# A four-layer graph transformer on one core: weight splits moved on GpSimd in layer 1, four low parts summed by DMA in layer 2, and row loads given other slots in layer 3

## The chip, the core and the metric

The kernel runs on one core of one Trainium2 chip, as one launch. The metric is the device time of the launch in microseconds; the lower the better. The engines are TensorE (PE), VectorE (DVE), ScalarE (ACT), GpSimd (POOL) and the queue of SyncE (SP), which issues nearly all DMAs.

## The reference, cut to what matters

256 nodes with 768 features pass four layers. Each layer adds a graph part and a mixing part to the stream, both from its layer norm, and then a third part from the layer norm of that sum. The change touches the third part of layers 1 and 2 (layers count from 0) and the first two of layer 3:

```python
# layer 1, third part: hidden_states = layernorm(x); its own norm, g1, b1, then q, k, v of a softmax attention
# layer 2, third part
qkv = (x @ qkv_w + qkv_b).reshape(B, N, 3, H, HD)
q = _layernorm(q, q_norm_w, q_norm_b)      # per head, 64 wide
k = _layernorm(k, k_norm_w, k_norm_b)
attn = softmax((q * scale) @ k.T)
# layer 3, graph part (GAT, 12 heads) and mixing part
ft = hh @ W_fc.T; a1 = (ft * attn_l).sum(-1); a2 = (ft * attn_r).sum(-1)
e = leaky_relu(a1[src] + a2[dst])          # softmax over the edges of a node
qkv = x @ w_qkv + b_qkv
A = (q * SCALE) @ k.T; attn = (1 + A + A*A/2) / sum; out = attn @ v @ w_proj + b_proj
```

## The kernel before, in words

The stream X, its norm and all intermediate results stay in SBUF, in an arena of 21 units of 1536 floats a partition. Weights come from HBM as panels of 128 x 2304 floats (1152 KB) into a ring of seven; biases come as rows, broadcast to 128 x 768 (384 KB), into three slots: slots 0 and 1 are the halves of `row_pair`, slot 2 is `row2` (printed as `row`).

The program is a list of stages on lanes. A lane has its own PSUM banks, panel slots and row slots. Each stage writes generators for each engine (`t` for PE, `v` DVE, `a` ACT, `p` POOL, `s` and `l` for SP: rows, and panels). Where two lanes run beside each other (a graph lane and a mixing lane in layers 0 to 3), `side_by_side` merges them once, at build time, by the stages' planned `time`; where one lane stands alone the stages simply follow each other. At run time each engine executes its list strictly in order. SP too: a load whose slot is not free holds up every load behind it (`fetch`, L245 to L249: wait for the slot's last user, then `dma_start`).

**Projections in three passes.** For the query, key and value projections of the third parts, weights and input are split into a rounded high part and a low part, the rest. `PanelParts` does it for weights: ACT rounds a panel to `later_weight_high` (L289, one instruction of 2304 columns), POOL subtracts in six cuts of 384 columns to `later_weight_low` (L295), and the panel's slot is free after that. `VectorPanel` leaves the subtraction to DVE. PE then runs three matmuls per product (L354 to L356). High and low lie in buffer pairs (`SplitBuffers`): a pair is taken again when the matmuls of its last user are done. Layer 1 has three pairs, layers 2 and 3 have two (`last_buffers`); all of them lie over units of the arena.

**Layer 1** (segment main1): `mix1` ends by tiles; after each token tile `TileNorm.drained` takes its statistics on DVE, POOL raises to the power -0.5 (L831), and DVE normalises (L863). A second norm follows at once, then `TurnTiles`: PE transposes (L921), DVE and ACT apply g1 and b1 (L909, L911), ACT rounds (L937) and DVE takes the low part (L949). The split of the second query panel stands on POOL behind the four powers of the two norms, and that of the first key panel behind it.

**Layer 2** (segment main2): six panels P0 to P5 (two each for query, key, value) are split in that order. The query projection drains to DVE (L2879 adds the bias), then `HeadNorm` on DVE (L2639 to L2646) with one power on POOL in the middle (L736, 24 columns), then the key projection's drains, its `HeadNorm`, the value drains, and the drains of the transposes of q and k (L2875). Between the query and the key projection PE runs `KeepWarm(30)` (L2791), 30 bf16 matmuls whose result nobody reads. On POOL the order is P0, two powers, P1, P2, P3, the query's L736, P4, P5, the key's L736.

**Layer 3** (lanes graph3 and mix3): `HeadMatrices` (L2459) reads the two small matrices from row slot 0. `head_scores` on DVE (L3451, L3452) multiplies by the rows `attn_l` and `attn_r`, then `EdgeSoftmax` goes head by head over PE, ACT and DVE (L2315 to L2388). The mixing lane makes q, key and value, adds `l3_projb` to X on DVE (`biased3`, L3476), then `PolynomialAttention` (L2499 to L2547). Rows of mix3 all use slot 2.

## Time and profile before

| what | value |
|---|---|
| device time, median of 3 runs (lowest, highest) | 1602.64 us (1601.87, 1602.77) |
| device time of the profiled execution | 1601.39 us |
| its span in the profile | 1599.6 us |
| PE, DVE, ACT, POOL busy | 91%, 54%, 29%, 37% of the span |
| mean granted TensorE clock | 0.945 |
| HBM read | 167.25 MB |

The device time of the profiled execution is 1.8 us more than its span (start and end of the launch). Busy PE is not PE at its peak. A share of busy time is a mean over stages; what an edit is worth is read in its own stage, from the wait that ends last there. Times within rows are microseconds from the start of the span.

### The profile page before, as it was taken

To read this page: it belongs to the slowest core of one execution; us is meant where nothing else is said; L and a number is where in the kernel's file an instruction comes from. 1 tells how busy PE (TensorE), PEld (TensorE's weight loads), DVE (VectorE), ACT (ScalarE), POOL (GpSimd) and SP (SyncE) were. 2 spreads that over 40 slices of the span, in tenths; PEclk is the share of its full clock that TensorE was granted. 3 is DMA by queue.
4 is the path that set the end of the run, shared out by engine and by line. 5 is a ranking of instruction groups with operands and counts; after the bars stand their busy time and mean duration, and the time that the engine had idled before them with its cause. 6 is when DMAs were issued, how large, how long until landed. Compare 5 with 4: busy or idle time off the path is not lost.

```text
span 1599.6 us, 17148 instructions
## 1 busy us (share of the span) xinstructions
PE 1460.8 (91%) x6633; PEld 1077.3 (67%) x6633; DVE 865.2 (54%) x1475; ACT 470.4 (29%) x899; POOL 594.6 (37%) x367
## 2 busy tenths in 40 slices
PE   6998987999999999989999888899998989988998
PEld 3575654576778866779975758655666756655775
DVE  5542979993029999451345553563235673456214
ACT  1002654541027766234401012300212130342113
POOL 0000977780019899268900025300003930002243
PEclk9999998699999999979999688999998999999899
DMA  5334322323344337254404034014415111231400
...
DMA packets 30481, 181.74 MB, mean 114 GB/s; under 512 B 4656, under 2 KB 5168, under 8 KB 13752
## 3 DMA queue, kind: packets, MB, share of 16 engines
...
q14 instruction: 28, 0.23, 0.0%
HBM read 167.25 MB, written 0.79 MB: 105 GB/s over the span
## 4 chain that ended last, share of the span: by engine, by line
PE 71%; DVE 19%; issue 3%; POOL 2%; ACT 2%; DMA 2%; SPq 1%; DVEq 0%; ACTq 0%; POOLq 0%
PE bank L576 17%; PE bank L447 10%; PE bank L547 5%; PE bank L354 4%; DVE arena L1385 4%; PE bank L355 4%; PE bank L356 4%; PE bank L1302 3%; PE bank L633 3%; PE bank L3045 2%; DVE arena L1408 2%; PE bank L2191 1%; PE bank L1091 1%; PE bank L1988 1%; PE bank L2009 1%
## 5 line engine op out<-in xcount | busy, mean ns | idle before, releaser
L1367 POOL TENSOR_TENSOR arena<-arena 128x1536 f32<-128x1536 f32 (+1 forms) x96 | 323.5, 3394 | 220.5 <-ACT arena L1337 219.9
L576 PE MATMUL bank<-panel,arena 128*128 128x384 f32 x1008 | 346.2, 492 | 1.7 <-DVE arena L902 1.2
L576 PEld LDWEIGHTS bank<-panel,arena 128*128 128x128 f32 x1008 | 191.8, 192 | 120.8 <-issue 5.3
L447 PE MATMUL bank<-arena,panel 128*128 128x256 f32 x1044 | 252.4, 386 | 5.9 <-DMA panel<-in_panels 2.3
L295 POOL TENSOR_TENSOR later_weight_low<-panel,later_weight_high 128x384 fp32r<-128x384 f32 x102 | 108.2, 1094 | 374.1 <-ACT later_weight_high L289 374.0
L1337 ACT ACTIVATE arena<-bank 128x512 f32<-128x512 f32 x384 | 203.2, 601 | 138.5 <-PE bank L1302 80.5
L447 PEld LDWEIGHTS bank<-arena,panel 128*128 128x128 f32 x1044 | 200.2, 193 | 41.5 <-issue 3.4
L1385 DVE TENSOR_REDUCE arena<-arena 128x32 f32<-128x2048 f32 x96 | 219.5, 2286 | 4.4 <-POOL arena L1367 1.0
L1302 PE MATMUL bank<-gate_pairs,gate_stack 128*128 128x512 f32 x384 | 157.5, 503 | 22.8 <-ACT arena L1337 12.8
L295 POOL TENSOR_TENSOR weight_low<-panel,weight_high 128x384 fp32r<-128x384 f32 x96 | 100.8, 1086 | 51.9 <-ACT weight_high L289 51.9
L1302 PEld LDWEIGHTS bank<-gate_pairs,gate_stack 128*128 128x128 f32 x384 | 75.0, 199 | 61.4 <-ACT arena L1337 15.8
L2850 DVE COPY arena<-bank 128x384 f32<-128x384 f32 x52 | 28.8, 557 | 138.6 <-PE bank L576 111.3
L2896 ACT ACTIVATE arena<-bank,cols 128x256 f32<-128x256 f32 x57 | 26.9, 478 | 239.8 <-PE bank L3045 186.1
L1408 DVE TENSOR_TENSOR arena<-arena,bank 128x512 f32<-128x512 f32 (+1 forms) x96 | 71.9, 749 | 31.4 <-ACT arena L1337 30.3
L547 PE MATMUL bank<-panel,arena 128*128 128x384 f32 x240 | 80.2, 495 | 4.3 <-DVE arena L2547 2.4
L289 ACT ACTIVATE later_weight_high<-panel 128x2304 fp32r<-128x2304 f32 x18 | 38.3, 2126 | 135.5 <-PE bank L3523 45.3
L547 PEld LDWEIGHTS bank<-panel,arena 128*128 128x128 f32 x240 | 46.0, 193 | 37.6 <-DVE arena L2547 2.9
L2889 DVE TENSOR_TENSOR arena<-bank,arena 128x384 f32<-128x384 f32 x44 | 24.4, 554 | 82.4 <-PE bank L547 50.7
L633 PE MATMUL bank<-panel,arena 128*128 128x384 f32 x192 | 66.3, 493 | 0.6 <-ACT arena L2896 0.6
L2044 POOL TENSOR_TENSOR arena<-arena,small_m 128x512 f32<-128x512 f32 x36 | 37.3, 1041 | 59.6 <-DVE small_m L2031 40.1
L2055 ACT ACTIVATE arena<-bank,small_m 128x256 f32<-128x256 f32 x72 | 33.4, 470 | 81.6 <-DVE small_m L2026 70.4
L831 POOL TENSOR_TENSOR small_g<-small_g,exponents 128x1 f32<-128x1 f32 x18 | 10.0, 557 | 126.0 <-DVE small_g L853 126.0
...
## 6 DMA issues: line engine op xcount, KB each, us to landing
panel<-in_panels SPq DMA_DIRECT2D x128, 1152.0 KB, 7.0
...
```

What stands on the lines that cost most here:

```text
L295: ins = pool.tensor_tensor(self.low[:, cut], self.load.ap[:, cut], self.high[:, cut], ALU.subtract)
L354: pe.matmul(ps, still[0], moving[0], start=start, stop=False)
L355: pe.matmul(ps, still[0], moving[1], start=False, stop=False)
L447: mm = pe.matmul(ps, w[:, c, o * P:(o + 1) * P], x[:, c, :], start=start, stop=stop)
L547: mm = pe.matmul(tiles[t].ps[:, 0:COLS], x[:, c, t * P:(t + 1) * P], w[:, c, :], start=(c == 0), stop=(c == KC - 1))
L576: mm = pe.matmul(ps, x[:, c, t * P:(t + 1) * P], w[:, c, :], start=start, stop=stop)
L633: mm = pe.matmul(tile.ps[:, 0:COLS], self.x[:, c, t * P:(t + 1) * P], w[:, c, :], start=(c == 0), stop=(c == KC - 1))
L1302: pe.matmul(tile.ps, self.stacks[b % 2][:, h, c * P:(c + 1) * P], self.pairs[:, n * 512:(n + 1) * 512], start=True, stop=True).then_inc(*t ...
L1337: act.activation(z[:, n * NB // 2:(n + 1) * NB // 2, h * LH:(h + 1) * LH], tile.ps.rearrange("p (n l) -> p n l", l=LH), ACT.Tanh, scale=0. ...
L1367: pool.tensor_tensor(z, z, q, ALU.mult).then_inc(*self.multiplied[i].by)
L1385: dve.tensor_reduce(self.out[:, c, b * NB:(b + 1) * NB], z, AX.X, ALU.add).then_inc(*self.summed[i].by)
L1408: self.lane.step("V", dve, dve.tensor_tensor(z, z, q, ALU.mult))
```

## The change

There are three separate edits. In layer 1 the second query panel's subtraction moves on POOL to between the two powers of the first norm, and the first key panel's subtraction waits until the input's low part is complete; the buffer pairs change places so that the second query panel has a pair that is free early. In layer 2 the six panels take turns in three pairs instead of two; for P2 to P5 ACT writes the negated high part into the low buffer, and POOL issues a DMA that adds the panel to it; the fillers are gone. In layer 3 the two score rows take slots 1 and 2, mix3 takes slots 0 and 1, and `biased3` stands ahead of the key projection.

```diff
+class MovedPanel(SplitPanel):
+
+    def __init__(self, lane, k, panel, buffers):
+        self.load = lane.panel(k.panel[panel])
+        self.high, self.low, self.before = buffers.take(self)
+        self.high_ready, self.negated, self.used = lane.mark("A"), lane.mark("A"), None
+        self.load.freed = self.ready = buffers.moved(self.low)
+
+    def round(self, act):
+        super().round(act)
+        act.wait_ge(*self.high_ready.at)
+        act.activation(self.low, self.high, ACT.Copy, scale=-1.0).then_inc(*self.negated.by)
+
+    def subtract(self, pool):
+        pool.wait_ge(*self.negated.at)
+        pool.dma_start(self.low.bitcast(F32), self.load.ap, accum_op=ALU.add, max_dma_last_dim=4608).then_inc(
+            self.ready.sem, 16)
+
+
 class SplitBuffers:
...
-    def __init__(self, pairs):
+    def __init__(self, pairs, summed=()):
         self.pairs, self.last, self.n = pairs, [None] * len(pairs), 0
+        self.summed, self.sums = summed, [0] * len(pairs)
...
+    def moved(self, low):
+        i = (self.n - 1) % len(self.pairs)
+        self.sums[i] += 1
+        return Load(low, None, self.summed[i], self.sums[i], None)
+
...
-    def __init__(self, lane, k, panels, buffers, after=(), kind=SplitPanel):
+    def __init__(self, lane, k, panels, buffers, after=(), kind=SplitPanel, inside=False, then=()):
         super().__init__(lane)
-        self.after, self.kind = after, kind
+        self.after, self.kind, self.inside, self.then = after, kind, inside, then
         self.parts = [kind(lane, k, panel, buffers) for panel in panels]
...
+    def split(self, pool):
+        wait_all(pool, self.after)
+        for part in self.parts:
+            part.subtract(pool)
+
     def p(self, pool):
-        if self.kind is SplitPanel:
-            wait_all(pool, self.after)
-            for part in self.parts:
-                part.subtract(pool)
+        if self.kind is not VectorPanel and not self.inside:
+            wait_all(pool, self.then)
+            self.split(pool)
         yield 0.0
...
-    def __init__(self, lane, k, x, out, eps, small, producer=None, ready=None, tiles_apart=True, combine=None):
+    def __init__(self, lane, k, x, out, eps, small, producer=None, ready=None, tiles_apart=True, combine=None,
+                 between=None):
         super().__init__(lane)
...
             marks[t] = lane.mark("V")
-        self.rooted = [lane.mark("P") for _ in range(NT)]
+        first = lane.mark("P")
+        self.between = between() if between else None
+        self.rooted = [first, lane.mark("P")]
         self.done = self.normed[-1]
...
                 *self.rooted[t].by)
+            if t == 0 and self.between:
+                self.between.split(pool)
             yield self.time / NT
...
                            for i in range(2)]
-            later_buffers, last_buffers = SplitBuffers(later_pairs + [spare_pair]), SplitBuffers(later_pairs)
+            later_buffers, last_buffers = SplitBuffers([later_pairs[0], spare_pair, later_pairs[1]]), SplitBuffers(later_pairs)
+            moved_buffers = SplitBuffers(later_pairs + [spare_pair], [sem(f"low{i}_summed") for i in range(3)])
             later_high = rounded("later_input_high", UNIT)
...
             qkv1 = PanelParts(S, k, [PANELS["l1_wq"]], later_buffers, after=[codes.done, codes.done_too]).parts
-            hid = TileNorm(S, k, X, tok(3), 1e-5, small_g, producer=mix1)
+            second1 = lambda: PanelParts(S, k, [PANELS["l1_wq"] + 1], later_buffers, after=[codes.done, codes.done_too],
+                                         inside=True)
+            hid = TileNorm(S, k, X, tok(3), 1e-5, small_g, producer=mix1, between=second1)
+            qkv1 = qkv1 + hid.between.parts
             nrm = TileNorm(S, k, tok(3), tok(4), 1e-5, small_g, ready=hid.normed)
-            qkv1 = qkv1 + PanelParts(S, k, [PANELS["l1_wq"] + 1], later_buffers, after=[mix1.done]).parts
             KeepWarm(S, k, 26)
...
                            parts=later_parts, after=[mix1.done])
-            qkv1 = qkv1 + PanelParts(S, k, [PANELS["l1_wk"]], later_buffers).parts
+            qkv1 = qkv1 + PanelParts(S, k, [PANELS["l1_wk"]], later_buffers, after=[mix1.done], then=[nT.split]).parts
             q1 = LinearFeatures(S, k, [(PANELS["l1_wq"], later_parts)], KC, plus_col_scaled(k, fea(6), "l1_bq", DH ** -0.5), "V",
...
             segments.append((S,))
-            qkv2 = list(PanelParts(S, k, [PANELS["l2_qkv"]], last_buffers, after=[att.done]).parts)
+            qkv2 = list(PanelParts(S, k, [PANELS["l2_qkv"]], moved_buffers, after=[att.done]).parts)
             def second2():
-                qkv2.extend(PanelParts(S, k, [PANELS["l2_qkv"] + 1], last_buffers, after=[both.done]).parts)
+                qkv2.extend(PanelParts(S, k, [PANELS["l2_qkv"] + 1], moved_buffers, after=[both.done]).parts)
...
-            qkv2 = qkv2 + PanelParts(S, k, [PANELS["l2_qkv"] + i for i in (2, 3)], last_buffers).parts
+            qkv2 = qkv2 + PanelParts(S, k, [PANELS["l2_qkv"] + i for i in (2, 3)], moved_buffers, kind=MovedPanel).parts
...
                 if dst_ == 4:
-                    qkv2 = qkv2 + PanelParts(S, k, [PANELS["l2_qkv"] + i for i in (4, 5)], last_buffers).parts
-                    KeepWarm(S, k, 30)
+                    qkv2 = qkv2 + PanelParts(S, k, [PANELS["l2_qkv"] + i for i in (4, 5)], moved_buffers, kind=MovedPanel).parts
                 lin = LinearTokens(S, k, [(PANELS["l2_qkv"] + at, later_parts)], 2, plus_row(tok(dst_), r_),
...
             G = lane("graph3", (0, 1, 2, 3), (0, 1, 2), (0, 1))
-            M = lane("mix3", (4, 5, 6, 7), (3, 4, 5, 6), (2,))
+            M = lane("mix3", (4, 5, 6, 7), (3, 4, 5, 6), (0, 1))
             segments.append((G, M))
...
             ft = HeadMatrices(G, k, XNT, mats, (tok(3), tok(4)), after=[t3.done])
-            G.nrow = 1
-            al = row(G, "attn_l")
-            ar = row(G, "attn_r")
+            al, ar = [G.load(row_slots, i, rows[ROWS[name]:ROWS[name] + 1, :].to_broadcast([P, D]))
+                      for i, name in ((1, "attn_l"), (2, "attn_r"))]
...
                                after=[t3.done])
+            pb3 = row(M, "l3_projb")
+            biased3 = Vector(M, lambda dve, step: dve.tensor_tensor(
+                X, X, pb3.ap.unsqueeze(1).to_broadcast([P, NT, D]), ALU.add), rows=[pb3], after=[t3.done])
             key = LinearFeatures(M, k, [(PANELS["l3_qk"] + 2, XNT)], KC, act_col(k, fea(16), ACT.Identity, "l3_kb"), "A")
...
             vb3.freed = val.done
-            pb3 = row(M, "l3_projb")
-            biased3 = Vector(M, lambda dve, step: dve.tensor_tensor(
-                X, X, pb3.ap.unsqueeze(1).to_broadcast([P, NT, D]), ALU.add), rows=[pb3], after=[t3.done])
             poly = PolynomialAttention(M, k, fea(15), fea(16), tok(17), fea(18),
```

On POOL, in layer 1, these rows stood (the L831 rows are the powers of the two norms; L295 are cuts of a weight subtraction; first query panel, powers, second query panel, first key panel, first value panel):

```order
L295 TENSOR_TENSOR later_weight_low<-panel,later_weight_high 128x384 x5
L831 TENSOR_TENSOR small_g<-small_g,exponents 128x1 [waits main1_vector_done] x4
L295 TENSOR_TENSOR later_weight_low<-panel,later_weight_high 128x384 [waits main1_scalar_done,mix1_vector_drained]
L295 TENSOR_TENSOR later_weight_low<-panel,later_weight_high 128x384 x5
L295 TENSOR_TENSOR later_weight_low<-panel,later_weight_high 128x384 [waits main1_scalar_done]
L295 TENSOR_TENSOR later_weight_low<-panel,later_weight_high 128x384 x5
```

With the change the same place reads (L863 is the former L831):

```order
L295 TENSOR_TENSOR later_weight_low<-panel,later_weight_high 128x384 x5
L863 TENSOR_TENSOR small_g<-small_g,exponents 128x1 [waits main1_vector_done]
L295 TENSOR_TENSOR later_weight_low<-panel,later_weight_high 128x384 [waits main1_scalar_done,mix1_scalar_drained,mix1_vector_drained]
L295 TENSOR_TENSOR later_weight_low<-panel,later_weight_high 128x384 x5
L863 TENSOR_TENSOR small_g<-small_g,exponents 128x1 [waits main1_vector_done] x3
L295 TENSOR_TENSOR later_weight_low<-panel,later_weight_high 128x384 [waits main1_scalar_done,mix1_vector_drained,main1_vector_done]
L295 TENSOR_TENSOR later_weight_low<-panel,later_weight_high 128x384 x5
```

The second query panel moved ahead of three powers, and the key panel gained a wait for DVE.

On POOL, in layer 2, from P2 to the key's power (L295 cuts of P2 to P5, L736 the powers of the two head norms):

```order
L295 TENSOR_TENSOR later_weight_low<-panel,later_weight_high 128x384 [waits main2_scalar_done]
L295 TENSOR_TENSOR later_weight_low<-panel,later_weight_high 128x384 x5
L736 TENSOR_TENSOR small_g<-small_g,exponents 128x24 [waits main2_vector_done]
L295 TENSOR_TENSOR later_weight_low<-panel,later_weight_high 128x384 [waits main2_scalar_done]
L295 TENSOR_TENSOR later_weight_low<-panel,later_weight_high 128x384 x5
L295 TENSOR_TENSOR later_weight_low<-panel,later_weight_high 128x384 [waits main2_scalar_done]
L295 TENSOR_TENSOR later_weight_low<-panel,later_weight_high 128x384 x5
L736 TENSOR_TENSOR small_g<-small_g,exponents 128x24 [waits main2_vector_done]
```

And with the change (L327 is the adding DMA, L765 the former L736):

```order
L295 TENSOR_TENSOR later_weight_low<-panel,later_weight_high 128x384 x5
L327 DMA later_weight_low<-panel 128x2x1152 [waits main2_scalar_done] x2
L765 TENSOR_TENSOR small_g<-small_g,exponents 128x24 [waits main2_vector_done]
L327 DMA later_weight_low<-panel 128x2x1152 [waits main2_scalar_done] x2
L765 TENSOR_TENSOR small_g<-small_g,exponents 128x24 [waits main2_vector_done]
```

The 24 cuts are gone; the DMAs of P4 and P5 stand behind the query's power.

On SP, in layer 3, from the head matrices on (rows are `attn_l`, `attn_r`, then four panels of q, key and value, then the two rows of mix3):

```order
L248 DMA row_pair<-in_head_mats 128x256 [waits main2_vector_done]
L248 DMA panel<-in_panels 128x2304 [waits main2_pool_done]
L248 DMA row_pair<-in_rows 128x768 [waits main2_vector_drained]
L248 DMA row_pair<-in_rows 128x768 [waits graph3_products_ready]
L248 DMA panel<-in_panels 128x2304 [waits main2_pool_done]
L248 DMA panel<-in_panels 128x2304 [waits main2_products_ready]
L248 DMA panel<-in_panels 128x2304 [waits mix3_products_ready] x2
L248 DMA row<-in_rows 128x768 [waits main2_vector_drained]
L248 DMA row<-in_rows 128x768 [waits mix3_vector_drained]
```

And with the change:

```order
L248 DMA row_pair<-in_head_mats 128x256 [waits main2_vector_done]
L248 DMA panel<-in_panels 128x2304 [waits low1_summed]
L248 DMA row_pair<-in_rows 128x768 [waits main2_vector_drained]
L248 DMA row<-in_rows 128x768 [waits main2_vector_drained]
L248 DMA row_pair<-in_rows 128x768 [waits graph3_products_ready]
L248 DMA panel<-in_panels 128x2304 [waits low2_summed]
L248 DMA panel<-in_panels 128x2304 [waits main2_products_ready]
L248 DMA panel<-in_panels 128x2304 [waits mix3_products_ready] x2
L248 DMA row_pair<-in_rows 128x768 [waits graph3_vector_done]
```

The load that waits for the head matrices to be read is now `l3_projb`'s, at the place where `attn_r`'s stood; the value bias waits for the scores only.

## Rows read from the trace of the kernel before

**Rows 1.** Timeline of layer 1, second norm and turn: start, us, engine, what [idle before].

```profile
950.65 0.55 POOL L831 TENSOR_TENSOR small_g<-small_g,exponents 128x1 f32<-128x1 f32 x1 [7.21 <-DVE small_g L853]
...
954.06 0.68 DVE L863 TENSOR_SCALAR arena<-arena,small_g 128x768 f32<-128x768 f32 x1 [0.19 <-POOL small_g L831]
...
956.23 4.35 POOL L295 TENSOR_TENSOR later_weight_low<-panel,later_weight_high 128x384 fp32r<-128x384 f32 x4
956.30 1.34 DVE L863 TENSOR_SCALAR arena<-arena,small_g 128x768 f32<-128x768 f32 x1 [0.66 <-POOL small_g L831]
...
960.23 1.77 DVE L949 TENSOR_TENSOR later_input_low<-arena,later_input_high 128x256 fp32r<-128x256 f32 x2 [0.50 <-ACT later_input_high L937]
...
964.26 0.76 DVE L949 TENSOR_TENSOR later_input_low<-arena,later_input_high 128x256 fp32r<-128x256 f32 x2 [0.66 <-ACT later_input_high L937]
...
965.08 0.58 PE L354 MATMUL bank<-later_input_high,later_weight_high 128*128 128x256 f32 x1 [6.51 <-DVE later_input_low L949]
```

**Rows 2.** Timeline of layer 2, DVE: head norms, small operations, drains.

```profile
1234.59 0.17 DVE L3388 TENSOR_SCALAR small_g<-small_g 128x2 f32<-128x2 f32 x1
...
1243.36 1.75 DVE L2639 TENSOR_REDUCE small_g<-arena 128x24 f32<-128x1536 f32 x1
1245.15 0.91 DVE L2640 TENSOR_SCALAR small_g<-small_g 128x24 f32<-128x24 f32 x1
1246.09 2.50 DVE L2641 TENSOR_TENSOR arena<-arena,small_g 128x1536 f32<-128x1536 f32 x1
...
1258.20 2.56 DVE L2646 TENSOR_TENSOR arena<-arena,small_g 128x1536 f32<-128x1536 f32 x1 [4.28 <-POOL small_g L736]
...
1278.44 1.76 DVE L2646 TENSOR_TENSOR arena<-arena,small_g 128x1536 f32<-128x1536 f32 x1 [5.10 <-POOL small_g L736]
1280.24 1.95 DVE L2879 TENSOR_TENSOR arena<-bank,row 128x384 f32<-128x384 f32 x4
1282.11 5.51 DVE L2875 TENSOR_SCALAR arena<-bank,cols 128x256 f32<-128x256 f32 x12
```

**Rows 3.** Timeline of layer 2, POOL: the query's power, then P4 and P5.

```profile
1254.01 4.17 POOL L736 TENSOR_TENSOR small_g<-small_g,exponents 128x24 f32<-128x24 f32 x1
1258.14 16.15 POOL L295 TENSOR_TENSOR later_weight_low<-panel,later_weight_high 128x384 fp32r<-128x384 f32 x12
```

**Rows 4.** Timeline of layer 2, ACT: softmax of the gates, then the rounding of P2.

```profile
1229.09 0.23 ACT L1787 ACTIVATE arena<-arena 128x28 f32<-128x28 f32 x1 [8.30 <-DVE arena L1768]
1236.58 2.13 ACT L289 ACTIVATE later_weight_high<-panel 128x2304 fp32r<-128x2304 f32 x1 [7.26 <-PE bank L356]
```

**Rows 5.** Timeline of layer 2, PE: fillers, first matmul of the value projection, transposes.

```profile
1242.57 6.65 PE L2791 MATMUL bank<-iota,ident 128*128 128x512 bf16 x30
...
1265.56 0.66 PE L354 MATMUL bank<-later_weight_high,later_input_high 128*128 128x384 f32 x1 [3.85 <-issue]
...
1280.69 3.80 PE L663 MATMUL bank<-ident,arena 128*128 128x128 f32 x24
```

**Rows 6.** SP, 780 to 1000: issue to landing of 17 panel loads.

```profile
DMA to landing us min/median/max: 5.0/6.8/15.8
```

**Rows 7.** Windows: us, PE, PEld, DVE, ACT, POOL busy, granted clock, DMA share, GB/s.

```profile
865.00:870.00 5.00, 5.00 (x17) 3.01 (x16) 2.55 (x4) 0.00 (x0) 2.27 (x1) 1.00 1.02 429
```

**Rows 8.** Timeline of layer 3, DVE: the two operations that wait for a row.

```profile
1357.42 1.76 DVE L3451 TENSOR_TENSOR arena<-arena,row_pair 128x1536 f32<-128x1536 f32 x1 [4.07 <-DMA row_pair<-in_rows]
...
1415.26 1.76 DVE L3476 TENSOR_TENSOR arena<-arena,row 128x1536 f32<-128x1536 f32 x1 [4.59 <-DMA row<-in_rows]
```

**Rows 9.** Timeline of layer 3, PE: its waits at both places.

```profile
1360.23 1.56 PE L447 MATMUL bank<-arena,panel 128*128 128x256 f32 x6 [2.29 <-DMA panel<-in_panels]
1364.61 0.39 PE L2315 MATMUL bank<-ident,small_g 128*12 128x128 f32 x2 [2.81 <-DVE small_g L3452]
...
1418.86 1.09 PE L2330 MATMUL bank<-ident,arena 128*128 128x128 f32 x4 [5.89 <-DVE small_g L2354]
...
1423.46 1.36 PE L2511 MATMUL bank<-arena 128*64 128x256 f32 x8
```

## The prediction

> **What bounds the kernel now.** I read the page first. PE is busy 91% of the span, but the chain that ended last leaves it in three places which this change touches, so I went to the timelines there, engine by engine, then to the windows and the landing times of DMAs. The reader should look at the bracket behind a row, which says how long the engine stood before it and for whom.
>
> In layer 1, PE stands 6.51 us before the first pass of the query projection and waits for the low part of its input, which DVE makes [rows 1]. DVE is slow there: the normalisation takes 1.34 us against 0.68, and two cuts of L949 take 1.77 against 0.76. The slow ones run while POOL subtracts the second query panel, the fast ones while it does not.
>
> In layer 2 the bound is DVE: from 1243.36, when the head norm of the query begins, to 1282.11 + 5.51 = 1287.62, when the last transpose is drained, it is either at work or waits for POOL [rows 2]. L2641 takes 2.50 us beside POOL's cuts; the same kind of operation with POOL quiet, L2646 at 1278.44, takes 1.76. A small operation takes 0.17 us with POOL quiet (L3388) and 0.91 beside it (L2640). PE runs fillers here, and then waits 3.85 us for the first value panel [rows 5].
>
> In layer 3 DVE waits 4.07 us for a row and then, at the end of the value drains, 4.59 us for another [rows 8], and PE pays with 2.81 and 5.89 us [rows 9].
>
> **Layer 1.** The second query panel's cuts move to between two powers of the first norm. POOL stood 7.21 us before the second of them [rows 1], and six cuts take 5.8 to 6.6 (the row's 4 take 4.35), so they fit and I cost them at nothing; were the gap shorter, the second power would be late by the difference. The weights of that panel came long before. What leaves the chain to 965.08 is the slowness of DVE: 1.34 - 0.68 = 0.66 and 1.77 - 0.76 = 1.01 us. The single L949 between them hides behind ACT. The key panel's cuts start a little later than the input's end, as before, and have the whole query projection as cover. Gain 1.7 us; bounds 0 (ACT, not DVE, is late next) and 2.0 (the single L949 too).
>
> **Layer 2, DVE without POOL's cuts.** A head norm is three operations of 1.76, two reductions of 1.75 and two small ones of 0.17 around one power of 4.17 [rows 2, 3]; I have added 0.04 between operations. From 1243.36: 1.75 + 0.17 + 1.76 + 1.76 + 1.75 + 0.17 and gaps is 7.6, so the power starts at 1251.0, ends at 1255.2, L2646 ends at 1257.2. Four drains of the key (1.95) end at 1259.2, its norm takes 7.6 + 4.2 + 1.9 and ends at 1273.0, where before L2646 ended at 1280.2. If nothing else were late, four value drains and 12 of the transposes (1.95 + 5.51) would end at 1280.5: a gain of 7.1 us, the most this edit can give.
>
> **Layer 2, the panels.** What is late next is the value projection, since P4's and P5's DMAs stand on POOL behind the query's power, though ACT has them ready sooner (their pairs are free when the query projection and the first half of the key projection are done). So both are issued at about 1255.3. Let X be the time from issue to ready for one adding DMA, and T the spacing of a second one right behind it. No row shows such a DMA. The nearest row below is the fastest plain load of the same bytes, 5.0 us; the nearest above is the slowest, 15.8 [rows 6]. A panel is 1.18 MB; at the 429 GB/s of the fullest window [rows 7] it moves in 2.75 us, which leaves 2.25 as the fixed part. To add, the engines also have to read the destination, so I double the moving part: T = 5.5, X = 2.25 + 5.5 = 7.75, and with a bit for POOL's issue I take X = 8.5. I stay nearer to the low end, for the high one is of a load that stood in a queue. The Trainium skill, Collectives: The Full Stack, section on the bandwidth ceiling, gives 31 GB/s an engine divided by the number of sources, two for an add; over 16 engines that would be T = 4.8 and X near 7, an estimate by that page, and the gain 1.4 us more than mine.
>
> P2: ACT is done with the gates at 1229.3 [rows 4], rounds (2.13) and negates (taken as 2.13 too), so the DMA is issued at 1233.8 and ready at 1242.3. Without the 6.65 us of fillers PE wants it at 1242.6 [rows 5]. P3: rounding starts when its pair is free, 1236.58 [rows 4], the DMA at 1240.9, ready 1249.4, wanted at 1242.6 + 6.25 = 1248.8. The key projection then ends near 1255.7 (it took 1261.71 - 1249.22 = 12.5 before), and DVE, busy until 1257.2, loses nothing. With X up to 11 that still holds.
>
> P4 is ready at 1255.3 + 8.5 = 1263.8, P5 at 1269.3. PE has stood some 8 us by then. Before, it stood 3.85 us and the value projection took 1280.69 - 1265.56 = 15.1 us instead of 12.5, at a granted clock of first 1.2 and then 2.4 GHz; I take 15.1 again. It ends at 1278.9. The last value drain and the 12 transpose drains follow: 0.6 + 5.51, so DVE is done at 1285.0 against 1287.6. **Gain 2.6 us**: 4.5 of the 7.1 go to the panels. Bounds: with X = 5.0 the projection ends at 1275.4 and the gain is 6.1; with X = 15.8 and T = 13.5 see the rivals. ACT's four extra negations have ACT idle around them; POOL is relieved of 24 cuts, on which nobody else waits.
>
> **Layer 3.** Both score rows are there long before DVE asks, since SP issues them right behind the head matrices. `head_scores` starts at 1357.42 - 4.07 = 1353.4 and ends 4.1 us sooner. PE used that time for three matmul groups of the key projection (1.3 us of its 1.56-us row), so it gains 4.1 - 1.3 = 2.8 [rows 8, 9]. SP's blocked load is still there, `l3_projb` now, so the panels behind it come no sooner: the 2.29 us wait at 1360.23 becomes part of the wait for the scores. `biased3` moves to DVE's next free moment, 1.76 us in a gap, and its row has landed by then. At its old place 4.59 + 1.76 = 6.3 us leave DVE. PE's 5.89 us do not all go: the score pieces of the last two heads still pass ACT, DVE and PE, and I work their chain out to L2511 at 1419.4 where it was at 1423.46 [rows 9], 4.0 us. Together **6.9 us**. Bounds: 4.0 (one of the two waits is made up by PE's other work) and 8.0 (some 1 us more, my estimate, if PE's clock does not fall in the shorter wait).
>
> **Sum.** 1.7 + 2.6 + 6.9 = 11.2 us off. The profiled execution took 1601.39 us (span 1599.6), which gives 1590.2; the median of the runs is 1.25 us higher, so I forecast 1602.64 - 11.2 = **1591.4**. A measurement of this kernel can tell about 0.2%, 3.2 us, from no change.
>
> **The rivals.**
> *The adding DMAs are slow* (slower than before). If X = 15.8 and T = 13.5 (1.18 MB at 87 GB/s), P4 is ready at 1271.1, P5 at 1284.6; PE stands before both, the second half (6.25 and 2.5 for the clock) ends at 1293.3, and DVE at 1299.4: 11.8 lost, with the other edits 1602.64 + 11.8 - 8.6 = 1605.8. The place is PE's wait for the value panels. The edit itself costs from X = 11 on, where DVE ends at 1287.6 again; the whole change costs from about T = 12, X = 14. For it: no row shows the rate of an add, and the DMA is issued by POOL in software. Against it: little else is loaded in that stretch. Chance 0.12.
> *The adds cost somewhat more than I take*, X of 11 to 14: layer 2 gives -0 to -8, total 1594 to 1602. Chance 0.15.
> *The row waits are hidden*: PE-bound work takes the place of one wait in layer 3, 4.0 instead of 6.9, total 1594.3. For it: PE is busy 91% of the span. Against it: both waits show as idle time of PE. Chance 0.15.
> *The fast case*: X near 5 and the clock better, total 1602.64 - 1.7 - 6.1 - 8.0 = 1586.8. Chance 0.13.
> *The move in layer 1 does nothing*, since POOL's cuts slow DVE at the new place, or ACT bounds: 1593.1; inside my range. My forecast within 3 us has 0.45.
>
> **The numbers.** The range goes from the fast case, a little below, to the end of the second rival with most of it inside: 1585.5 to 1600. Faster by over 0.2% (below 1599.4) in all cases but the slow one and a part of the second: 0.85; within 0.2%: 0.07; slower: 0.08.
>
> **What would show it.** L949 x2 near 0.8 us and PE's first pass about 1.7 us sooner after the end of mix1. In layer 2, L2641 at 1.76 and L2640 at 0.17; the time from a POOL DMA to PE's first pass of the value projection gives X; PE's wait there should be some 8 us. In layer 3 no DVE wait for a row, L2511 nearly 7 us sooner against the layer's start. I am wrong if PE waits for P2 or P3 by over 3 us, if DVE's operations stay slow beside the DMAs, or if the power on POOL is held up by issuing them.

## The result, and the profile after

The changed kernel took **1593.88 us** (median of 4 runs, 1593.81 to 1594.84) where the kernel before took 1602.26 us beside it (4 runs, 1601.43 to 1602.77): ratio 0.9949, 95% interval 0.9934 to 0.9963, so 8.4 us less. The forecast was 1591.4. The profiled execution took 1593.82 us with a span of 1592.0; the mean granted clock is 0.942, before 0.945. In this text line numbers of the changed kernel are those before plus 25 to 35: L863 answers to L831, L897 to L863, L983 to L949, L765 to L736, L476 to L447, L605 to L576, L2675 to L2641, L2680 to L2646, L2913 to L2879, L2533 to L2499, L2545 to L2511; the three passes of PE are L379 to L381.

From the page of the changed kernel, engines, then DMA queues, then DMA issues (KB each, median us from issue to landing):

```profile
PE 1453.3 (91%) x6590; PEld 1075.9 (68%) x6603; DVE 855.9 (54%) x1475; ACT 478.9 (30%) x903; POOL 568.0 (36%) x347
...
q0 software_dynamic: 1088, 4.72, 1.7%
...
later_weight_low<-panel POOLq DMA_DIRECT2D x4, 1152.0 KB, 9.4
```

The queue q0 is new: it holds the four adding DMAs, 1088 packets for 4.72 MB.

**Where the time went.** Five instructions that both programs have cut the program into stages: an aggregate of the first norm of layer 1's third part (942.43 us before), an aggregate of the norm at layer 1's end (1087.39), the first copy of layer 2's gate scores (1227.67), an aggregate of layer 3's norm (1331.17), and a reciprocal in the end of layer 3 (1559.74). All are DVE's. Their starts in the changed kernel are 944.93, 1087.52, 1229.99, 1330.26 and 1552.19. So:

| stretch | before | changed | difference |
|---|---|---|---|
| start to layer 1's third part (nothing is edited in it) | 942.43 | 944.93 | +2.50 |
| layer 1's third part | 144.96 | 142.59 | -2.37 |
| layer 1's end to the gates of layer 2 (nothing is edited) | 140.28 | 142.47 | +2.19 |
| layer 2's third part | 103.50 | 100.27 | -3.23 |
| layer 3 | 228.57 | 221.93 | -6.64 |

Layers 2 and 3 gave what was forecast or a little more. Layer 1 gave its gain back in a stretch without an edit, and the start of the program was later by 2.5 us.

**Layer 1.** Timeline of the changed kernel, POOL and DVE:

```profile
945.91 6.09 POOL L295 TENSOR_TENSOR later_weight_low<-panel,later_weight_high 128x384 fp32r<-128x384 f32 x6
953.14 0.55 POOL L863 TENSOR_TENSOR small_g<-small_g,exponents 128x1 f32<-128x1 f32 x1 [1.15 <-DVE small_g L887]
```

```profile
948.68 1.50 DVE L897 TENSOR_SCALAR arena<-arena,small_g 128x768 f32<-128x768 f32 x1
...
958.79 0.68 DVE L897 TENSOR_SCALAR arena<-arena,small_g 128x768 f32<-128x768 f32 x1 [0.66 <-POOL small_g L863]
...
962.06 0.76 DVE L983 TENSOR_TENSOR later_input_low<-arena,later_input_high 128x256 fp32r<-128x256 f32 x2 [0.85 <-ACT later_input_high L971]
...
965.09 0.76 DVE L983 TENSOR_TENSOR later_input_low<-arena,later_input_high 128x256 fp32r<-128x256 f32 x2 [0.66 <-ACT later_input_high L971]
```

The six cuts of 6.09 us fit between the two powers and leave POOL 1.15 us idle. They slow one DVE operation at the new place to 1.50 us, but nobody waits for that one. The operations on the chain are at 0.68 and 0.76 where [rows 1] have 1.34 and 1.77. The last cut starts at 965.09, at 964.26 before, and the stretch began 2.50 us later, so the input's low part is 1.67 us sooner against the stretch.

**Layer 2.** POOL, DVE and PE of the changed kernel:

```profile
1253.49 4.19 POOL L765 TENSOR_TENSOR small_g<-small_g,exponents 128x24 f32<-128x24 f32 x1 [8.62 <-DVE small_g L2678]
1257.64 2.44 POOL L327 DMA_DIRECT2D later_weight_low<-panel  x2
```

```profile
1247.63 0.18 DVE L2674 TENSOR_SCALAR small_g<-small_g 128x24 f32<-128x24 f32 x1
1247.85 1.76 DVE L2675 TENSOR_TENSOR arena<-arena,small_g 128x1536 f32<-128x1536 f32 x1
...
1257.71 1.76 DVE L2680 TENSOR_TENSOR arena<-arena,small_g 128x1536 f32<-128x1536 f32 x1 [4.32 <-POOL small_g L765]
...
1273.36 1.76 DVE L2680 TENSOR_TENSOR arena<-arena,small_g 128x1536 f32<-128x1536 f32 x1 [4.32 <-POOL small_g L765]
...
1277.60 0.56 DVE L2913 TENSOR_TENSOR arena<-bank,row 128x384 f32<-128x384 f32 x1 [1.42 <-PE bank L381]
1280.72 0.56 DVE L2913 TENSOR_TENSOR arena<-bank,row 128x384 f32<-128x384 f32 x1 [2.57 <-PE bank L381]
1281.19 5.51 DVE L2909 TENSOR_SCALAR arena<-bank,cols 128x256 f32<-128x256 f32 x12
```

```profile
1253.23 0.44 PE L379 MATMUL bank<-later_weight_high,later_input_high 128*128 128x384 f32 x1 [1.22 <-DMA later_weight_low<-panel]
...
1266.44 0.66 PE L379 MATMUL bank<-later_weight_high,later_input_high 128*128 128x384 f32 x1 [6.67 <-issue]
```

DVE's operations are at 1.76 and 0.18 throughout, beside POOL's issues and the adding DMAs too, where [rows 2] have 2.50 and 0.91. The last operation of the key's norm starts at 1273.36, 27.5 us behind the first of the query's at 1245.85; in [rows 2] it is 1278.44, 35.1 us behind 1243.36. That is 7.6 us, of which the value drains behind it give a part back. What bounds is now PE, which stood 6.67 us. The row names no releaser; that it waits for P4 is shown below, where P4's DMA goes first and the wait is gone. From the DMA's issue at 1257.64 to PE's first pass at 1266.44 is 8.8 us: that is X, taken as 8.5. DVE waits 1.42 and 2.57 us for the value and ends at 1286.70 instead of 1287.62, in a layer that begins 2.32 us later: 3.2 us of gain.

Windows of the changed kernel (us, PE, PEld, DVE, ACT, POOL busy, granted clock, DMA share, GB/s) show how fast the two DMAs of P4 and P5 move:

```profile
1260.00:1264.00 4.00, 0.00 (x0) 0.00 (x0) 3.90 (x7) 0.00 (x0) 0.09 (x1) 0.86 1.05 184
1264.00:1268.00 4.00, 1.56 (x5) 1.59 (x6) 3.93 (x3) 0.00 (x0) 0.00 (x0) 0.50 1.05 184
1268.00:1272.00 4.00, 4.00 (x20) 4.00 (x19) 1.01 (x2) 0.00 (x0) 2.86 (x1) 0.78 1.04 184
1272.00:1276.00 4.00, 4.00 (x25) 4.00 (x24) 2.60 (x3) 0.00 (x0) 1.33 (x1) 1.00 0.02 4
```

All sixteen engines are full and move 184 GB/s; a panel of 1.18 MB takes 6.4 us, which is T, taken as 5.5. By the Trainium skill, Collectives: The Full Stack, section on the bandwidth ceiling, 31 GB/s an engine halved for the two sources of an add would make 248 GB/s over 16 engines and T = 4.8, an estimate by that page. The trace does not agree: 184 GB/s are 11.5 GB/s an engine where that estimate has 15.5, and the measurement decides.

**Layer 3.** DVE and PE of the changed kernel:

```profile
1352.48 1.76 DVE L3486 TENSOR_TENSOR arena<-arena,row_pair 128x1536 f32<-128x1536 f32 x1
...
1359.64 1.76 DVE L3506 TENSOR_TENSOR arena<-arena,row_pair 128x1536 f32<-128x1536 f32 x1
```

```profile
1359.66 0.39 PE L2349 MATMUL bank<-ident,small_g 128*12 128x128 f32 x2 [2.63 <-DVE small_g L3487]
...
1407.08 2.08 PE L2533 MATMUL bank<-arena 64*128 64x256 f32 x8 [2.73 <-DVE arena L2913]
...
1413.08 1.09 PE L2364 MATMUL bank<-ident,arena 128*128 128x128 f32 x4 [1.73 <-DVE small_g L2388]
...
1416.11 1.26 PE L2545 MATMUL bank<-arena 128*64 128x256 f32 x8
```

Neither DVE operation waits for its row any more (4.07 and 4.59 us in [rows 8]). L2545 is at 1416.11, against 1423.46 in [rows 9] with a layer that begins 0.91 us sooner: 6.4 us of gain. But a wait of 2.73 us for a value drain is new.

### The profile page after: what moved, and what is told of

The parts are those of the page before. It is cut to its first block, busy times and chain, and to the rows that moved or that the text cites. A ratio compares the mean times of both kernels' runs of the same rounds, so it can differ in the third digit from the quotient of the medians.

```text
span 1592.0 us, 17059 instructions
## 1 busy us (share of the span) xinstructions
PE 1453.3 (91%) x6590; PEld 1075.9 (68%) x6603; DVE 855.9 (54%) x1475; ACT 478.9 (30%) x903; POOL 568.0 (36%) x347
## 3 DMA queue, kind: packets, MB, share of 16 engines
q0 software_dynamic: 1088, 4.72, 1.7%
## 4 chain that ended last, share of the span: by engine, by line
PE 72%; DVE 19%; issue 4%; ACT 2%; DMA 1%; POOL 1%; SPq 1%; DVEq 0%; ACTq 0%; POOLq 0%
PE bank L605 18%; PE bank L476 10%; PE bank L576 5%; PE bank L379 5%; DVE arena L1419 5%; PE bank L380 4%; PE bank L381 4%; PE bank L1336 3%; PE bank L662 3%; DVE arena L1442 2%; PE bank L3080 2%; PE bank L2225 1%; PE bank L1125 1%; PE bank L2022 1%; PE bank L2043 1%
## 5 line engine op out<-in xcount | busy, mean ns | idle before, releaser
L605 PE MATMUL bank<-panel,arena 128*128 128x384 f32 x1008 | 348.9, 495 | 2.1 <-DVE arena L936 1.2
L605 PEld LDWEIGHTS bank<-panel,arena 128*128 128x128 f32 x1008 | 193.3, 194 | 122.7 <-issue 8.0
L476 PE MATMUL bank<-arena,panel 128*128 128x256 f32 x1044 | 249.8, 383 | 3.6 <-issue 1.9
L476 PEld LDWEIGHTS bank<-arena,panel 128*128 128x128 f32 x1044 | 198.6, 192 | 37.9 <-issue 3.1
L295 POOL TENSOR_TENSOR later_weight_low<-panel,later_weight_high 128x384 fp32r<-128x384 f32 x78 | 76.9, 1021 | 360.0 <-ACT later_weight_high L289 360.0
L295 POOL TENSOR_TENSOR weight_low<-panel,weight_high 128x384 fp32r<-128x384 f32 x96 | 100.9, 1088 | 51.9 <-ACT weight_high L289 51.9
L576 PE MATMUL bank<-panel,arena 128*128 128x384 f32 x240 | 80.2, 495 | 4.3 <-DVE arena L2581 2.4
L576 PEld LDWEIGHTS bank<-panel,arena 128*128 128x128 f32 x240 | 46.1, 193 | 37.5 <-DVE arena L2581 2.9
L863 POOL TENSOR_TENSOR small_g<-small_g,exponents 128x1 f32<-128x1 f32 x18 | 10.0, 558 | 121.8 <-DVE small_g L887 121.8
```

What stands on the lines that cost most here:

```text
L295: ins = pool.tensor_tensor(self.low[:, cut], self.load.ap[:, cut], self.high[:, cut], ALU.subtract)
L476: mm = pe.matmul(ps, w[:, c, o * P:(o + 1) * P], x[:, c, :], start=start, stop=stop)
L576: mm = pe.matmul(tiles[t].ps[:, 0:COLS], x[:, c, t * P:(t + 1) * P], w[:, c, :], start=(c == 0), stop=(c == KC - 1))
L605: mm = pe.matmul(ps, x[:, c, t * P:(t + 1) * P], w[:, c, :], start=start, stop=stop)
```

## The experiments

Twelve kernels ran, each beside the kernel before. In a table at the end of this section their profiles are cut into the same five stretches as above, since a median holds all stages and their drift at once.

### Each edit alone

The kernel before, with one of the three edits and nothing of the other two; of each edit one line is shown. Layer 1:

```diff
-            hid = TileNorm(S, k, X, tok(3), 1e-5, small_g, producer=mix1)
+            hid = TileNorm(S, k, X, tok(3), 1e-5, small_g, producer=mix1, between=second1)
```

> The kernel before with the layer-1 edit alone. Theory A (the three terms add up, and what unchanged stages gave back in the profile of the change is chance): 1.7 us less than before by the term of the prediction, so about 1600.6 where before is at 1602.3; the end of the input's low part 1.7 us sooner against the start of mix1, both cuts by DVE at 0.76. Theory B (the edit only shifts TensorE's clock falls): the low part is sooner by 1.7 all the same, but the end of the program by 0.5 or less. Theory C (the 2 us by which unchanged work in layer 0 came later in the profile of the change belong to the queue of the adding DMAs): this kernel has no such DMA, so its first stages stand within 0.5 us of those of before.

Measured 1602.75 us (11 runs), before 1603.19 (21 runs), ratio 0.9999 (0.9990 to 1.0008). Theory B. The low part came sooner as forecast, and the stretch up to layer 1's end is 2.37 us shorter; the next stretch, with no edit, is 2.18 us longer, so **0.2 us** stays. And the first of the five instructions is 2.3 us later, at 944.72, here too, without an adding DMA, which speaks against theory C.

Layer 2:

```diff
-            qkv2 = qkv2 + PanelParts(S, k, [PANELS["l2_qkv"] + i for i in (2, 3)], last_buffers).parts
+            qkv2 = qkv2 + PanelParts(S, k, [PANELS["l2_qkv"] + i for i in (2, 3)], moved_buffers, kind=MovedPanel).parts
```

> The kernel before with the layer-2 edit alone. Theory A: 3.4 us less than before (what the two profiles show between the start of the query's head norm and the end of the transposes' drains), the bounds 2.6 to 3.4; about 1599.0 where before is at 1602.3. Theory B (the wait of 6.7 us for the value panel lowers TensorE's clock behind it as well): 1.5 or less. Theory C (a queue for DMAs issued by POOL costs some 2 us at the start of the program): the first stages are 1.5 to 2.5 us later than in before, as in the profile of the change, and the whole gains 1.4 or less.

Measured 1600.13 us (11 runs), 3.1 below the 1603.19, ratio 0.9984 (0.9975 to 0.9992). Theory A: layer 2 is 3.4 us shorter (100.11 us against 103.50), and layer 3 gives at most 0.4 us of it back (228.96 against 228.57). The start is 1.75 us later, as theory C has it, but the whole did not gain less for it, and other kernels below separate that lateness from the adding DMAs.

Layer 3:

```diff
-            M = lane("mix3", (4, 5, 6, 7), (3, 4, 5, 6), (2,))
+            M = lane("mix3", (4, 5, 6, 7), (3, 4, 5, 6), (0, 1))
```

> The kernel before with the layer-3 edit alone. Theory A: 6.4 to 6.9 us less than before, 1595.4 to 1595.9 where before is at 1602.3; DVE waits for no row in layer 3. Theory B (the row waits are hidden in part): 4.0. Theory C for the start as with the layer-1 edit alone: first stages within 0.5 us of before, since no DMA is issued by POOL.

Measured 1595.59 us (5 runs), 7.6 below the 1603.19, ratio 0.9955 (0.9943 to 0.9968, so 5.1 to 9.1 us). Theory A; the stretch itself is 6.7 us shorter.

### Is it the DMA, or the third pair?

```diff
-            qkv2 = qkv2 + PanelParts(S, k, [PANELS["l2_qkv"] + i for i in (2, 3)], moved_buffers, kind=MovedPanel).parts
+            qkv2 = qkv2 + PanelParts(S, k, [PANELS["l2_qkv"] + i for i in (2, 3)], moved_buffers).parts
```

and the same for P4 and P5.

> The whole change, but P2 to P5 keep POOL's cuts (three buffer pairs, no fillers, no negation and no adding DMA). Theory A (the DMA is what frees DVE and POOL): DVE's operations of the head norms go back to 2.50 us beside POOL's cuts and the small ones to 0.91; the key's norm ends near where it did before, so layer 2 gains 0 to 1 us instead of 3.4 and the whole is at 1596.5 to 1597.5. Theory B (the third pair and the missing fillers are the gain, the DMA only another way): within 1 us of 1593.9. Theory C for the start: as before within 0.5 us, as there is no DMA from POOL.

Measured 1596.56 us (5 runs), ratio 0.9961 (0.9948 to 0.9973). Layer 2 takes 103.57 us, as long as before: the whole gain of that edit hangs on the DMA. The start is late here too (944.40), without an adding DMA. Timeline of this kernel, DVE and PE:

```profile
1249.68 1.76 DVE L2675 TENSOR_TENSOR arena<-arena,small_g 128x1536 f32<-128x1536 f32 x1
...
1266.78 2.51 DVE L2675 TENSOR_TENSOR arena<-arena,small_g 128x1536 f32<-128x1536 f32 x1
...
1279.70 1.76 DVE L2680 TENSOR_TENSOR arena<-arena,small_g 128x1536 f32<-128x1536 f32 x1 [5.09 <-POOL small_g L765]
```

```profile
1266.81 0.66 PE L379 MATMUL bank<-later_weight_high,later_input_high 128*128 128x384 f32 x1 [9.66 <-issue]
```

PE has its first value panel at 1266.81, against the layer's start only 0.9 us later than with the DMA. DVE is what differs: the query's norm is quick here too up to the power (POOL did its cuts earlier, thanks to the third pair), the key's is slow beside the 12 cuts of P4 and P5, and its last operation starts 6.9 us later against the layer's start than in the changed kernel. So the adding DMA hardly brings the panel sooner; it leaves DVE alone. Of the expectation one detail missed: the query's L2675 does not go back to 2.50 us.

### The layer-1 edit taken out of the whole change

> The whole change with the layer-1 edit undone. In the profiles of three kernels that have the layer-1 edit TensorE's clock is 1.00 at 1010 to 1020 us and 0.83 at 1070 to 1080 and at 1090 to 1100; in three that lack it, 0.83, 1.00 and 1.00. Theory A (the layer-1 edit's 1.7 us is lost again to these two falls of the clock, where it had saved one): within 0.8 us of the whole change, 1593.2 to 1594.7, with the clocks of the second pattern. Theory B (the layer-1 edit is worth 1.7 us and the falls are chance): 1595.6.

Measured 1591.68 us (5 runs, 1591.30 to 1594.58), ratio 0.9930 (0.9917 to 0.9942): 2.2 us less than the changed kernel, below both theories. The clocks are those of the second pattern, as theory A has it, and the stretches from 942 to 1228 us together take 285.24 us, the same as before, against 285.06 in the changed kernel. The rest is the start of the program: it is at 942.57 in this profile and at 944.93 and 944.20 in the two of the changed kernel. Where in the program that arises is told further down.

### Why the gain of layer 1 is lost

Windows with layer 1's edit (the changed kernel), then without (the kernel before); columns as above:

```profile
1010.00:1020.00 10.00, 8.76 (x68) 6.03 (x68) 8.23 (x20) 7.55 (x32) 7.85 (x8) 1.00 0.01 2
1070.00:1080.00 10.00, 8.15 (x32) 6.81 (x31) 5.35 (x9) 3.03 (x5) 0.00 (x0) 0.83 0.00 0
1090.00:1100.00 10.00, 8.07 (x30) 4.65 (x30) 5.09 (x13) 0.00 (x0) 0.54 (x1) 0.83 0.89 353
```

```profile
1010.00:1020.00 10.00, 8.89 (x58) 6.00 (x60) 7.32 (x18) 6.01 (x27) 6.57 (x7) 0.83 0.01 2
1070.00:1080.00 10.00, 7.62 (x38) 6.45 (x37) 6.73 (x11) 3.85 (x7) 0.00 (x0) 1.00 0.00 0
1090.00:1100.00 10.00, 8.13 (x36) 4.90 (x34) 5.65 (x14) 0.00 (x0) 0.54 (x1) 1.00 0.89 352
```

Between 1000 and 1100 us the granted clock falls once without the edit, to 1.2 GHz, near 1012 us; with it that fall is gone and there are two others, as PE restarts behind the same short waits near 1072 and 1095 us. Of the 14 profiles of this study six have the edit and no fillers there, and six lack the edit; each shows the pattern of its group. The time since the program's start does not decide it: the kernel with layer 2's edit alone comes to this stretch at 944.18 and has the pattern without the edit, the one with pieces of 2304 bytes comes at 943.18 and has the other. What differs is the work within the stretch, which the edit brings 2.4 us forward by 975 us. DVE's starts in the changed kernel, less those before, give the account. The low part is 1.67 us sooner and PE's clock is back up earlier behind it (0.7 us more, by 975). The missing fall gives 1.5 (3.9 in all by 1023), and the one at 1072 takes 1.55 of it back, which leaves the 2.37 of the stretch. The one at 1095 then takes 1.7. The rest of the 2.19, 0.5 us, lies between 1190 and 1228 us, where the granted clock from 1195 to 1230 is 0.84 instead of 0.89. The test is to fill the two waits:

```diff
                            affine=("g2", "gb2"))
+            KeepWarm(S, k, 8)
...
            t2 = norm_by_tiles(down, 8)
+            KeepWarm(S, k, 5)
```

> The whole change with 8 fillers on TensorE ahead of the first feed-forward projection of layer 1 (the wait of 1.85 us at 1072 us) and 5 ahead of the first projections of layer 2's first parts (the wait of 1.24 us at 1095 us). Theory A (TensorE's clock falls as it restarts behind these waits, and each fall costs some 1.6 us): both groups at clock 1.00, 2.5 to 3.2 us less than the whole change, 1590.7 to 1591.4. Theory B (the fall only moves on to a later wait, as it did when the layer-1 edit went in): within 1 us of 1593.9. Theory C (fillers in the way): 1 us more.

Measured 1590.47 us (5 runs, 1587.22 to 1591.10), ratio 0.9914 (0.9901 to 0.9928). PE of the changed kernel, and then of this one:

```profile
1072.03 9.56 PE L476 MATMUL bank<-arena,panel 128*128 128x256 f32 x36 [1.85 <-issue]
```

```profile
1069.70 1.89 PE L2825 MATMUL bank<-iota,ident 128*128 128x512 bf16 x8
1071.72 8.01 PE L476 MATMUL bank<-arena,panel 128*128 128x256 f32 x36
...
1093.43 11.88 PE L605 MATMUL bank<-panel,arena 128*128 128x384 f32 x36 [0.16 <-DVE arena L936]
```

The 36 matmuls start 127.1 us behind the first of the five instructions in both kernels, so the fillers do not bring them forward; they take 8.01 us instead of 9.56. The two stretches from 942 to 1228 us take 281.71 us instead of 285.06: 3.35 us, a little more than theory A has. The clock from 1195 to 1230 us is as low as in the changed kernel (0.83), so some 0.4 us stay lost against the kernel before. Why the earlier work changes where the clock falls is not shown; that these falls are what the edit's gain is lost to is.

### P4's DMA ahead of the power

```diff
                 if dst_ == 4:
-                    qkv2 = qkv2 + PanelParts(S, k, [PANELS["l2_qkv"] + i for i in (4, 5)], moved_buffers, kind=MovedPanel).parts
+                    qkv2 = qkv2 + PanelParts(S, k, [PANELS["l2_qkv"] + 5], moved_buffers, kind=MovedPanel).parts
...
+                if dst_ == 3:
+                    qkv2 = qkv2 + PanelParts(S, k, [PANELS["l2_qkv"] + 4], moved_buffers, kind=MovedPanel).parts
                 if dst_ < 5:
                     normed2.append(HeadNorm(S, k, tok(dst_), tok(6), small_g, after=[lin.done]))
```

> The whole change, with the adding DMA of P4 issued by POOL ahead of the power of the query's head norm and that of P5 behind it, as before. Theory A (what bounds layer 2 now is the value projection, which waits 6.67 us for P4 since its DMA stands behind that power): P4's DMA is issued near 1250, ready near 1259.5, TensorE waits under 1 us for it and DVE does not wait for the value (1.42 and 2.57 us in the changed kernel); the transposes' drains end 4 us sooner, the whole at 1589.5 to 1590.5. Theory B (the power on POOL becomes late behind the DMA's issue): the power is late by 1.2 us at most and the gain is 2.8. Theory C (P4's DMA and the plain loads of the output projection's panels hold each other up, so P5 comes no sooner): gain 1 us or less.

Measured 1589.02 us (4 runs, 1588.13 to 1590.54), ratio 0.9911 (0.9897 to 0.9924). POOL and PE of this kernel:

```profile
1248.83 1.20 POOL L327 DMA_DIRECT2D later_weight_low<-panel  x1 [5.04 <-ACT later_weight_low L323]
1252.41 4.19 POOL L765 TENSOR_TENSOR small_g<-small_g,exponents 128x24 f32<-128x24 f32 x1 [2.39 <-DVE small_g L2678]
1257.07 1.22 POOL L327 DMA_DIRECT2D later_weight_low<-panel  x1 [0.47 <-ACT later_weight_low L323]
```

```profile
1260.49 0.41 PE L379 MATMUL bank<-later_weight_high,later_input_high 128*128 128x384 f32 x1 [1.84 <-DVE arena L2913]
```

The power is not late, since POOL still stands 2.39 us before it. PE's 6.67 us are gone, and the 1.84 that stay are for a bank that DVE has to drain. Layer 2 takes 96.69 us instead of 100.27, so 3.6 us of the 4.9 by which the whole is below the changed kernel; the profile starts 1.0 us sooner too. Theory A; DVE no longer waits for the value.

### The same bytes in smaller pieces

```diff
-        pool.dma_start(self.low.bitcast(F32), self.load.ap, accum_op=ALU.add, max_dma_last_dim=4608).then_inc(
+        pool.dma_start(self.low.bitcast(F32), self.load.ap, accum_op=ALU.add, max_dma_last_dim=2304).then_inc(
```

> The whole change with each adding DMA in pieces of 2304 bytes instead of 4608, so twice as many descriptors for the same bytes. Theory A (the time of an adding DMA is that of its bytes): traffic of P4 and P5 together still 12.6 us, POOL's issue 1.2 us each. Theory B (it is paid by the descriptor): POOL's issue about 2.4 us each, the traffic of the two up to 25 us; then PE waits for P5 too and layer 2 ends some 12 us later, the whole at 1604 to 1606.

One run, 1592.06 us. The queue's line in layer 2, 1225 to 1290 us, for this kernel:

```profile
q0 software_dynamic: 2112, 4.72, 42.6%
```

Twice the packets, and 42.6% of the stretch against 41.7% in the changed kernel; POOL's issue of two takes 2.61 us instead of 2.44, PE's first value pass comes 8.9 us behind it, and layer 2 takes 100.30 us against 100.27. Theory A: between these two sizes the DMA is paid by its bytes.

### Layer 3 in its two halves

Slots alone (the score rows to slots 1 and 2, mix3 on 0 and 1, `biased3` at its old place):

> The kernel before with the row slots of layer 3 alone; the addition of l3_projb to X stays behind the value drains. Theory A (the prediction: 2.8 us from the scores' rows, the 4.0 us at the end from the addition's new place): 2.8 us less than before. Theory B (with two slots the row l3_projb needs not wait for l3_vb, so its 4.59 us wait goes with the slots too, and only the 1.76 us of the addition stay): 5.0 to 6.0 us less.

The early addition alone (all rows of mix3 in slot 2):

> The kernel before with the addition of l3_projb ahead of the key projection alone, all rows of the mixing lane still in slot 2. Theory A (the prediction's second term by itself): 3.6 to 4.0 us less than before, the wait of 4.07 us for the scores' row still there. Theory B (the row l3_vb now waits in the single slot until DVE has done the addition, and SP's queue with it): the value drains wait for their row, 2 us less or no gain.

Slots alone: 1595.06 us (4 runs), before 1602.91 (15 runs), ratio 0.9948 (0.9934 to 0.9961); the stretch of layer 3 is **7.2 us** shorter than before. The early addition alone: 1603.73 us (10 runs), ratio 1.0002 (0.9993 to 1.0011); the stretch takes 228.57 us, exactly as before. So the slots do all of it, more than theory B, and the addition's move gives nothing. It may take about 0.5 us back (221.37 us against 221.83 with layer 3's edit alone), but the nine profiles with both halves differ by as much among themselves (221.83 to 222.39), so that is not shown. Of the kernel with slots alone, DVE and PE:

```profile
1406.87 0.56 DVE L2913 TENSOR_TENSOR arena<-bank,row_pair 128x384 f32<-128x384 f32 x1
1407.34 1.75 DVE L3510 TENSOR_TENSOR arena<-arena,row_pair 128x1536 f32<-128x1536 f32 x1
```

```profile
1410.93 0.84 PE L2364 MATMUL bank<-ident,arena 128*128 128x128 f32 x4 [1.20 <-DVE small_g L2388]
1413.41 1.09 PE L2364 MATMUL bank<-ident,arena 128*128 128x128 f32 x4 [1.64 <-DVE small_g L2388]
```

and of that with the early addition alone, PE:

```profile
1364.37 0.59 PE L2349 MATMUL bank<-ident,small_g 128*12 128x128 f32 x2 [6.33 <-DVE small_g L3487]
...
1415.61 1.13 PE L2533 MATMUL bank<-arena 64*128 64x256 f32 x8 [2.73 <-DVE arena L2913]
...
1420.58 1.08 PE L2364 MATMUL bank<-ident,arena 128*128 128x128 f32 x4 [2.17 <-DVE small_g L2388]
```

With two slots the addition finds its row although it stands where it stood, and costs its 1.75 us only; PE stands 1.20 and 1.64 us where it stood 5.89 and 0.49. With the early addition the 5.89 us of [rows 9] go as well, but the merged order of the two lanes is another: the last value matmuls are a group of 12 on PE (from 1407.63) where they are a group of 6 before (from 1407.97). The last value drain comes at 1414.84 instead of 1410.11, and PE waits 2.73 us for it, then 2.17, and 6.33 us for the scores where it stood 2.29 and 2.81 before. No value drain waits for its row there, so theory B has the missing gain right but not its cause.

### Both gains together, and the changed kernel again

> The whole change with both edits that gained: P4's adding DMA ahead of the query's power, and the 8 and 5 fillers at 1072 and 1095 us. Theory A (the two gains are in different stages and add up): 3.3 us (fillers) and 3.7 to 4.9 us (P4) less than the whole change, 1585.5 to 1587.5. Theory B (with the clock kept up early, it falls in another place): 1588 to 1590.

> The changed kernel once more, beside the others. Every theory: 1593.9 us as before within 1 us. If the early stages' drift (2.5 us in its first profile, 0.1 in that of the same kernel without the layer-1 edit) is chance, its profile now shows another drift at 160 us, and the time moves with it, down to 1591.5; if the drift belongs to the kernel, 1.5 us or more of it is there again.

With P4's DMA first and the two fillers: **1586.13 us** (4 runs, 1585.02 to 1586.65), ratio 0.9891 (0.9876 to 0.9906), 16.8 us less than before and 7.8 less than the changed kernel beside it. Both gains stand in their own stretches, 3.3 and 3.7 us. The changed kernel again: 1593.92 us (5 runs), ratio 0.9942 (0.9929 to 0.9954), its start at 944.20, so late again, by 1.8 us.

The starts of the five instructions in the profiles, and the lengths of the four stretches between them (worked out from the starts):

| kernel | first start | 942 to 1087 | 1087 to 1228 | layer 2 | layer 3 |
|---|---|---|---|---|---|
| before | 942.43 | 144.96 | 140.28 | 103.50 | 228.57 |
| changed | 944.93 | 142.59 | 142.47 | 100.27 | 221.93 |
| changed again | 944.20 | 142.57 | 142.46 | 100.29 | 222.29 |
| layer 1 alone | 944.72 | 142.59 | 142.46 | 103.68 | 228.77 |
| layer 2 alone | 944.18 | 145.03 | 140.26 | 100.11 | 228.96 |
| layer 3 alone | 943.00 | 145.03 | 140.28 | 103.54 | 221.83 |
| change without layer 1 | 942.57 | 144.94 | 140.30 | 100.04 | 221.83 |
| change with POOL's cuts | 944.40 | 142.57 | 142.47 | 103.57 | 222.05 |
| with fillers | 944.63 | 141.02 | 140.69 | 100.25 | 222.23 |
| P4 first | 943.94 | 142.53 | 142.45 | 96.69 | 222.39 |
| P4 first and fillers | 944.39 | 141.02 | 140.70 | 96.63 | 222.28 |
| pieces of 2304 bytes | 943.18 | 142.57 | 142.45 | 100.30 | 221.92 |
| slots alone | 943.23 | 144.94 | 140.28 | 103.52 | 221.37 |
| addition alone | 942.52 | 144.94 | 140.28 | 103.52 | 228.57 |

Each stretch repeats within 0.6 us wherever its edit is the same, and the first three within 0.3. The first start does not.

## Why the prediction was right or wrong

The time, 1593.88 us, lies in the range and 2.5 us above the forecast, and the direction is the forecast one. The steps fared unequally, and two of them failed. That the sum still came this near is in part luck: in layer 3 one half of the edit gives what both were to give.

- **Layer 1, 1.7 us: the mechanism held, the value did not.** The cuts fit, DVE went to 0.68 and 0.76, the low part was 1.67 us sooner. But the step from there to the end of the program, taken as one to one, failed: 0.2 us arrives. TensorE's clock falls in other places in the kernels with the edit, and the stretch up to the gates of layer 2 gives back 2.2 us. The fillers show the cause: with them the same stretches are 3.35 us shorter.
- **Layer 2, 2.6 us: right, slightly short.** 3.2 to 3.4 us. DVE's operations and X (8.8 for 8.5) came as worked out. T was mis-sized: 6.4 us and not 5.5. It cost nothing: the traffic of the DMAs ends by 1272 us, and PE, at half clock at first behind its wait, is done with P4 at 1273.4. PE's wait was 6.67 us for some 8 because its key projection ended later, not because P4 came sooner, so that is no gain. The surplus is the value projection: 14.1 us from its first pass (1266.44) to the transposes (1280.52), where 15.1 were taken. The wait for P3 of 1.22 us was not forecast; it was under the 3 us that the prediction named and lay beside DVE's norm.
- **Layer 3, 6.9 us: the sum right (6.4 to 6.6), the split wrong.** The prediction put 4.0 us down to the addition's new place. The two runs with half of it say that slots alone give 7.2 us and the new place alone nothing. The step that failed was "At its old place 4.59 + 1.76 = 6.3 us leave DVE", credited to the move: the 4.59 go with the second slot, and what the move saves of the 1.76 is lost to a new wait of 2.73 us for a value drain, since the lanes are merged in another order. The first term, 2.8 us from earlier scores, came near: PE's waits there went from 2.29 + 2.81 to 2.63, 2.5 us less.
- **The rivals.** Slow adds did not occur: X would have had to be 11 or more. The rival "the row waits are hidden" names 1594.3 us, close to what was measured, but by a mechanism that the runs exclude: layer 3 gave all of its term.
- **What no step held:** the first 942 us, in which no edit lies. Between the two profiles they moved by 2.5 us, which with layer 1's loss of 1.5 and the surplus of 0.4 in layers 2 and 3 makes the difference of 3.6 between 11.2 and the 7.55 us by which the last of the five instructions is sooner.

Where these first 942 us move can be read from the profiles. Operation by operation the changed kernel is 1.4 us behind the kernel before at 97 us, 2.0 at 172 us, and 2.3 to 2.5 from 330 on. The first and largest piece lies in PE's sixteen score matmuls at the program's start, here of the kernel before, and then of the changed one:

```profile
18.43 4.11 PE L1091 MATMUL bank<-arena 128*128 128x512 bf16 x16 [5.74 <-DVE arena L1020]
```

```profile
18.65 5.28 PE L1125 MATMUL bank<-arena 128*128 128x512 bf16 x16 [5.74 <-DVE arena L1054]
```

They begin at half speed (granted clock 0.50 from 18 to 22 us in the changed kernel) and come to full speed after about nine of them in the one, and only at their end in the other. Over the 14 profiles they take 4.03 to 5.28 us, and whoever is slow here is late at 942: the three below 4.2 us start at 942.43 to 942.57, the two at 5.28 at 944.72 and 944.93. The second piece, 0.6 us, is PE's restart behind a wait of 5.4 us at 152 us, with a granted clock of 0.50 instead of 0.71 from 152 to 156.

So the clock moves the start, in work that no edit touches. The adding DMAs are not it (the kernel without the layer-1 edit has them and starts at 942.57; that with layer 1 alone has none and is at 944.72). One kernel profiled twice gave 944.93 and 944.20, so at least 0.7 us is chance. What makes the clock rise sooner or later is open: the eight profiles with the layer-1 edit lie at 943.18 to 944.93 and the six without at 942.43 to 944.18, and no run tells whether some of it belongs to the program. The kernel before itself took 1599.66 to 1605.68 us over 21 runs of one session.
